# Attention steps taken two by two, with the filler dealt out bank by bank

### What does this kernel compute?

```python
def layer(x):                      # x: (4, 4096, 1024), f32; 16 heads of 64
    Q, K, V = proj(Wq), proj(Wk), proj(Wv)
    S = scale * Q @ K.T            # causal: future keys are -inf
    O = softmax(S) @ V
    x = layernorm(x + O @ Wo.T)
    h = silu(x @ wg.T) * (x @ wu.T)       # hidden 3072, weights int * (1/127)
    return layernorm(x + h @ wd.T)
```

### Which lines change?

Steps are grouped in periods of two within a bank. A period begins with one wait for all values issued so far, does the second halves of the two steps of the period before, and then for each of its own steps the scores two steps ahead, the mask and the first half of the values; the filler comes at the period's end. Each bank's share of the filler is fixed ahead: 7.5 units (a unit is a matmul of 512 columns) are kept for the point between a bank's last second half and the first values of the next bank, and the rest is dealt out evenly to the bank's periods. The head that takes each half of the rows alternates by period instead of by half step. The masks of a step that lie in two strided pieces are multiplied in one operation instead of one for each head. In the set-up, eight units of the first filler go between `spread` and `gather_max`, and four between `gather_max` and `roots`.

```diff
+        work = filler(0)
+        rate = [filler_cost(0) / 68.0]
+        ...
+        def ahead(units):
+            for _ in range(units):
+                next(work)
...
         spread(0)
+        ahead(8)
         gather_max(0)
+        ahead(4)
         roots(0)
...
-                for h in range(2):
-                    n = 512 // 128
-                    tv = t[:, h * 512:(h + 1) * 512].rearrange(
-                        "p (b q) -> p b q", b=n)[:, 0:n:stride // 128, :]
-                    mv_ = m[:, h * 256:(h + 1) * 256].rearrange("p (b q) -> p b q", b=2)
-                    s_dve.inc(dve.tensor_mul(tv, tv, mv_))
+                tv = t.rearrange("p (h b q) -> p h b q", h=2, q=128)[:, :, 0:4:stride // 128, :]
+                mv_ = m.rearrange("p (h b q) -> p h b q", h=2, q=128)
+            s_dve.inc(dve.tensor_mul(tv, tv, mv_))
...
-        def values(j, phase):
+        def values(j, half_turn, turn_of_heads):
...
-            else:
-
-                wait(pe, s_pe, pv_at[j])
-            flip = (phase + j) % 2
...
+        def look_ahead(j):        # opens the next pass's filler if need be
+            ...
+                rate[0] = filler_cost(p) / 67.0
+                credit[0] = 0.0
+            scores(j)
...
-        for j in range(NJ + 1):
-            if j > 0:
-                values(j - 1, 0)
-            if j + 2 < NJ:
-                ...
-                scores(j + 2)
-            if j < NJ:
-                masks(j)
-            if j > 0:
-                values(j - 1, 1)
-                ...
-            settle(j)
-            credit[0] += rate[0]
-            fill(2.0 if (j > 0 and plan[j - 1]["last"]) else 4.0)
+        AT_END = 7.5
+        scores(0)
+        scores(1)
+        before = []
+        for n, now in enumerate(periods):
+            heads = n % 2
+            if before:
+
+                wait(pe, s_pe, pv_at[before[-1]])
+            for j in before:
+                values(j, 1, heads)
+                finished(j)
+            if now and plan[now[0]]["first"]:
+
+
+                steps = len(bank_steps(plan[now[0]]["g"]))
+                share = max(0.0, rate[0] * steps - AT_END) / ((steps + 1) // 2)
+            for j in now:
+                look_ahead(j + 2)
+                masks(j)
+                if plan[j]["first"] and j > 0:
+                    credit[0] += AT_END
+                    fill(0.1)
+                values(j, 0, heads)
+                settle(j)
+            credit[0] += share
+            fill(1.0)
+            before = now
```

More of the change, by code:

```diff
@@ L456, in build_program, with fill @@
         load_wq(2)
+        work = filler(0)
+        rate = [filler_cost(0) / 68.0]
+        credit = [0.0]
+        def fill(least):
+            if credit[0] < least:
+                return
+            while credit[0] > 0:
+                cost = next(work, None)
+                if cost is None:
+                    credit[0] = 0.0
+                    return
+                credit[0] -= cost
+        def ahead(units):
+            for _ in range(units):
+                next(work)
         squares(0, 1)
@@ L537, in values @@
             vt = vbuf[(p // 2) % 2]
-            if phase == 0:
+            if half_turn == 0:
                 wait(pe, pt_at[j][0], pt_at[j][1])
@@ L543, in values @@
                     wait(pe, s_dve, v_ready[p // 2])
-            else:
-                wait(pe, s_pe, pv_at[j])
-            flip = (phase + j) % 2
             for kb, q0, w, so in s["segs"]:
                 for half in range(2):
-                    h = half ^ flip
+                    h = half ^ turn_of_heads
                     r = slice(64 * half, 64 * half + 64)
@@ L555, in values @@
                                    pt[j % NPT][r, h * 512 + so:h * 512 + so + w],
-                                   start=(s["first"] and phase == 0),
-                                   stop=(s["last"] and phase == 1),
+                                   start=(s["first"] and half_turn == 0),
+                                   stop=(s["last"] and half_turn == 1),
                                    skip_group_check=True)
@@ L621, in x1_load @@
             s_x1[t // 4].inc(pool.dma_start(x1[t][:, :], xtok[t * 128:(t + 1) * 128, :]), 16)
[L623 to L628, removed]
-                return
[L630 to L635, removed]
+        def look_ahead(j):
+            nonlocal work
+            if j >= NJ:
+                return
+            s = plan[j]
+            if s["opens"] and j > 0:
+                for _ in work:
+                    pass
+                p = s["p"]
+                work = filler(p)
+                rate[0] = filler_cost(p) / 67.0
+                credit[0] = 0.0
+            scores(j)
@@ new lines, in finished @@
+        def finished(j):
+            done = plan[j]
+            if done["last"]:
+                u = done["unit"]
+                unit_out(u, j)
+                pending.append((j + 6, lambda u=u: unit_recip(u)))
+                pending.append((j + 16, lambda u=u: unit_scale(u)))
+                pending.sort(key=lambda e: e[0])
+            if done["p"] < NPASS - 1:
+                if j % 13 == 12:
+                    convert_piece()
+            else:
+                n = j - (NJ - 68)
+                if n < 8 and n % 2 == 0:
+                    wait(pool, s_pe, s_pe.n)
+                    wo_load(n // 2)
+                elif n >= 8 and n % 3 == 0 and n // 3 - 3 < NTT:
+                    wait(pool, s_pe, s_pe.n)
+                    x1_load(n // 3 - 3)
@@ L637, in build_program @@
+        NJ = len(plan)
+        periods = []
+        for j in range(NJ):
+            if periods and len(periods[-1]) == 1 and plan[periods[-1][0]]["unit"] == plan[j]["unit"]:
+                periods[-1].append(j)
+            else:
+                periods.append([j])
+        periods.append([])
+        AT_END = 7.5
         scores(0)
         scores(1)
-        NJ = len(plan)
-        for j in range(NJ + 1):
-            if j > 0:
-                values(j - 1, 0)
-            if j + 2 < NJ:
[L644 to L651, removed]
-                scores(j + 2)
-            if j < NJ:
-                masks(j)
-            if j > 0:
-                values(j - 1, 1)
[L657 to L674, removed]
-            settle(j)
-            credit[0] += rate[0]
-            fill(2.0 if (j > 0 and plan[j - 1]["last"]) else 4.0)
```

### Where does the old version spend its time?

One profiled execution on the slowest core, in us unless ns is written; L12 is line 12 of the kernel. 1 busy time (PEld: TensorE's weight loads), 2 busy tenths in 40 slices (PEclk: granted clock), 3 DMA queues, 4 the chain that ended last, 5 costly groups with the idle time before them and its releaser, 6 DMA issues.

```text
span 1491.5 us, 23901 instructions; the slowest of 8 cores (1483.7 to 1491.5 us)
## 1 busy us (share of the span) xinstructions
PE 1361.2 (91%) x8432; PEld 630.2 (42%) x8432; DVE 472.8 (32%) x950; ACT 725.3 (49%) x809; POOL 97.8 (7%) x190
## 2 busy tenths in 40 slices
PE   5989999999999999999997687889999999999998
PEld 3634434434434444434433333334444444444443
DVE  1432333333334333332423125622231222122222
ACT  0067666766776676666786793641101121130123
POOL 2000000000000000000000110011101101100100
PEclk9999999999999999999998899999999999999999
DMA  9913113222122223221321641038304423431422
GB/s 153 152 26 50 37 35 52 44 51 51 30 51 36 53 42 51 44 36 22 54 48 30 160 137 64 1 114 268 127 15 147 153 82 114 153 130 58 154 85 99
DMA packets 38863, 119.68 MB, mean 80 GB/s; under 512 B 13280, under 2 KB 13280, under 8 KB 36576
## 3 DMA queue, kind: packets, MB, share of 16 engines
q0 software_dynamic: 24096, 100.68, 28.7%
q1 hardware_dynamic: 14656, 17.47, 3.7%
HBM read 145.13 MB, written 27.39 MB: 116 GB/s over the span
## 4 chain that ended last, share of the span: by engine, by line
PE 81%; DVE 5%; DMA 5%; issue 5%; ACT 4%; POOL 0%; DVEq 0%; ACTq 0%; SPq 0%; POOLq 0%
PE ops L553 20%; PE gps L816 11%; PE ups L822 11%; PE dps L876 11%; PE sps L497 7%; PE pp L260 7%; PE pp L299 7%; PE pp L278 3%; DMA xb<-xP 3%; ACT pt L505 2%; PE dps L728 2%; DVE ostg L569 2%; DMA linvd<-rcol 1%; DVE vbuf L311 1%; DMA lb<-linvd 1%
## 5 line engine op out<-in xcount | busy, mean ns | idle before, releaser
L505 ACT ACTIVATE pt<-sps,cbias 128x1024 bf16<-128x1024 f32 x544 | 575.8, 1117 | 235.2 <-PE sps L497 229.8
L553 PE MATMUL ops<-pt,vbuf 64*65 64x512 bf16 (+3 forms) x2560 | 397.9, 361 | 49.4 <-DVE ostg L569 18.7
L553 PEld LDWEIGHTS ops<-pt,vbuf 64*65 64x65 bf16 x2560 | 150.2, 106 | 297.3 <-issue 293.7
L828 ACT ACTIVATE sgb<-gps 128x512 bf16<-128x512 f32 x96 | 57.3, 597 | 371.3 <-PE gps L816 371.3
L497 PE MATMUL sps<-qbuf,kbuf 64*128 64x512 bf16 (+3 forms) x1280 | 220.2, 353 | 10.8 <-ACT pt L505 9.7
L816 PE MATMUL gps<-x1T,wgu 128*128 128x512 bf16 x768 | 183.2, 382 | 0.0
L822 PE MATMUL ups<-x1T,wgu 128*128 128x512 bf16 x768 | 181.9, 380 | 0.0
L876 PE MATMUL dps<-wd,hbuf 128*128 128x512 bf16 x768 | 166.4, 379 | 0.0
L260 PE MATMUL pp<-xb,wkb 128*128 128x512 bf16 x512 | 134.4, 391 | 19.2 <-DMA xb<-xP 18.3
L831 DVE SCALAR_TENSOR_TENSOR hbuf<-ups,sgb 128x512 bf16<-128x512 f32 x96 | 66.4, 692 | 267.3 <-PE ups L822 267.3
L299 PE MATMUL pp<-wvb,xb 128*128 128x256 bf16 x1024 | 133.2, 277 | 12.2 <-DVE vbuf L311 12.1
(11 more groups left out here) (55 smaller groups left out, 594.9 us busy)
## 6 DMA issues: line engine op xcount, KB each, us to landing
wgu<-wgub POOLq DMA_DIRECT2D x96, 512.0 KB, 4.3
wgub<-wguP POOLq DMA_DIRECT2D x24, 512.0 KB, 6.2
xb<-xP POOLq DMA_DIRECT2D x8, 1024.0 KB, 38.2
lb<-linvd SPq DMA_DIRECT2D x32, 256.0 KB, 3.7
x<-xtok POOLq DMA_DIRECT2D x16, 512.0 KB, 4.3
yout<-x SPq DMA_DIRECT2D x15, 512.0 KB, 2.7
wdb<-wdP POOLq DMA_DIRECT2D x12, 512.0 KB, 6.1
wd<-wdb POOLq DMA_DIRECT2D x6, 1024.0 KB, 8.5
```

Source lines behind the costliest of these rows:

```text
L505: exp_at[j] = s_act.inc(act.activation(pt[j % NPT][:, :], buf[:, :], AF.Exp, bias=cbias[p % 2][:, 0:1]))
L553: mm = pe.matmul(ops[:, h * 512 + q0:h * 512 + q0 + w], vt[r, c0:c0 + 65], pt[j % NPT][r, h * 512 + so:h * 512 + so + w], start=(s["first" ...
L828: gps_free[0] = s_act.inc(act.activation(sgb[j][:, :], gps[:, :], AF.Silu, scale=QS))
```

### How long did it take before?

| what | value |
|---|---|
| time, median of 3 | 1495.09 us (1491.83 to 1698.76) |
| profiled execution: its own time | 1492.57 us |
| profiled execution: span, slowest core | 1491.5 us |
| TensorE matmul busy | 1361.2 us (91%) |
| ScalarE busy | 725.3 us (49%) |
| VectorE busy | 472.8 us (32%) |
| values, line 553: busy, idle before | 397.9 us, 49.4 us |
| scores, line 497: busy, idle before | 220.2 us, 10.8 us |
| exponential, line 505: busy | 575.8 us, 544 of 1117 ns |
| chain of waits: TensorE, VectorE | 81%, 5% of the span |

### What did the forecast say?

TensorE was taken to bound the kernel through the first seven passes. The terms 45 + 6 + 12 + 3 - 10 = 56 us, off 1495, gave about 1439 us, range 1422 to 1470.

### What happened to the run time?

The edit saved 4.5% of the run time.

The changed kernel took 1426.46 us (1493.46 before, in the same comparison): a ratio of 0.9553, 95% interval 0.9531 to 0.9575, or 67 us less.

What follows compares the result with a forecast made beforehand.

Steps and rivals of the forecast that it cites:

- The drain: Each step's values wait for their first half to drain; one wait per period behind filler gains 45 plus 6 us.
- The rival: Between scores and values: the 0.11 us is the transition's price, not the wait's; ends near 1480 us; within 2%: 0.14.
- The filler kept for a bank's end: At a bank's end, 7.5 fixed units cover the wait for the evacuation: 16.9 us in all, 12 counted.
- The masks: Masked steps: one operation for two helps, but values right behind their own exponential wait more; minus 10 us net.
- the other rival: Each of 160 masked steps holds TensorE about 0.6 us and the drain gains nothing: about 1550 us; slower: 0.04.
- The last pass: Pass 7, which has no filler: no gain counted.
- Work moved into the set-up: In the set-up: twelve units of filler moved there give about 3 us.

### Why was the prediction right, and where its terms were not?

The forecast was 1439 us, faster, and 1426.46 was measured, inside its range of 1422 to 1470. The main cause is the one it named: in the old order the second half of each step's values waited until the first half had left TensorE, and only one pair of scores stood between them. With everything else of the change kept, and only such a wait for the values just issued put back, last before each step's first half, the kernel took 1473.72 us instead of 1426.46. As many waits for values that had drained before left it at 1429.03 us, so it is the drain and not the wait instruction.

- **The drain, forecast at 45 us in passes 0 to 5 and 6 in pass 6:** right. It measures 47 us when put back in the form of the old order: by the copies that end the passes, on one core, 42 us up to the end of pass 5 (692.37 instead of 650.25), 2.4 in pass 6 and 1.7 in pass 7. It could be read beforehand only from start to start: values after scores began 0.32 us behind them where a plain pair is spaced by 0.21 to 0.22. No view of idle time shows it, because a matmul's modelled length covers the gap.
- **The rival, that going from scores to values costs the time:** wrong. In the changed kernel that step is made without a drain wait in 0.22 us. The Trainium skill, page "TensorEngine Tiling (Array Packing)", section Key Properties, says that changing the tiling mode, and not just the tile, drains the engine; scores and values both use 64 rows, and the trace agrees. From values to filler, 64 rows to 128, the rows show 0.31 (476.64 to 476.95), about 0.1 us more than a plain pair, and as much again on the way back (four filler matmuls of 0.22 take 0.97, from 476.95 to 477.92).
- **The filler kept for a bank's end, forecast at 12 us:** mis-sized. Put alone into the old order it took off 27 us (1492.22 to 1465.10); taken out of the changed kernel it cost 42 us (1468.14). The fault was to price it by one row, the wait for the copy out of PSUM (16.9 us in the stretch read, 18.4 in the whole attention). Two things were missing. First, TensorE also waits for the mask or the reciprocal that VectorE does right behind the copy: in passes 0 to 5 of before, the waits that end within 3 us of a copy's start come to 24.3 us (13.8 put down to the copy, 8.7 to masks, 1.8 to the reciprocal), and with the held part alone none of them is left. Second, on the slowest core four of these gaps were followed by 3.4 us each at half the granted clock (behind one idle stretch of 1.65 us, 1.66 us of work took 2.71); half of four times 3.4 us makes an estimated 7 us. Neither the old order with the held part nor the changed kernel has such a stretch in those passes. Against these 31 us, the waits for the filler's own casts and its bound on the scores, which lie elsewhere, rose from 11.6 to 20.9 us with the held part alone.
- **The masks, forecast at -10 us:** too pessimistic. The waits for masks were 25.9 us in the whole attention before and 24.1 after, although the values now stand directly behind their own step's exponential and mask; so the other rival, that each of the 160 masked steps would hold TensorE for 0.6 us, fell too. In the plain part of a bank ScalarE finishes early enough (an exponential of 1.12 us per step, in periods of about 2.4 us for two). Two mask operations instead of one gave 1428.74 us, which is hardly told from noise.
- **The last pass, forecast at nothing:** it became 2.2 us longer (84.02 to 86.23 on one core; 80.0 to 84.0 over the eight cores before, 84.7 to 86.6 after). It has no filler to put in front of the wait for the drain; that this is the reason was not tested.
- **Work moved into the set-up, forecast at 3 us:** not shown. The first bank's copy starts 2.3 us earlier (88.88 to 86.61), but with the held part alone and the old set-up it starts at 86.52. The work moved was not tried alone.

The parts do not add up: 47 for the drain and 42 for the held part, each taken out of the changed kernel, are more than the 67 us between the two kernels. The order by periods needs the held part more than the old order did: without it the next bank's first values stand right behind the last values of the one before, with one pair of scores between, and the waits behind copies in passes 0 to 5 are 35.7 us, against 24.3 in the old order, which had what filler its credit left over there. With a drain wait in every step and the held part, the new order is also some 9 us slower (1473.72) than the old one (1465.10); the last pass accounts for 4.6 of this on one core (83.3 and 87.9 us), and the rest was not traced. So the misses of the forecast, 15 to 30 us too little for the held part, 10 us of mask waits that did not come, and nothing charged for the last pass or for the new order itself, partly met; that the sum came within 13 us is in part luck.

### What carries over to other kernels?

A wait of an engine on its own last result may not show as idle time: compare the spacing from start to start with that of a plain pair, multiply by the number of steps, and put enough other work between producer and consumer. Where both halves of a step add to the same buffer, doing two steps at a time needs one wait for the drain instead of two, and with filler in front of it that one cost nothing visible here. Price a gap at a stage's end by all waits that end there, and by the clock granted behind it, not by its largest row.

### What did the runs show of the hardware?

- Four idle times of TensorE of 1.58 to 1.71 us were followed by 3.4 us each at half the granted clock (0.50); seven of the same length in the same passes were not, nor were the shorter ones there (0.72 to 0.99 us). A gap's price can thus be more than its length, in one case by some 1 us in the first 2.7 us alone; which gaps bring the clock down stays open.
- The place of a wait among others mattered. A drain wait with a second wait behind it, already met, made values start 0.66 us after the values before; with the drain wait last it was 0.55, and the kernels took 1514 and 1474 us. It looks as if the second wait is taken up only once the first has cleared; the runs show the cost, and the mechanism was not tested further.
